# Constant products ahead of fifteen waits of TensorE, and four key projections moved earlier, in a two-layer decoder

**Profile.** The page is one execution under the profiler, slowest core; times in us unless marked ns, Lnnn a source line. Parts: engine busy times, 40 slices in busy tenths (PEclk is TensorE's granted clock), DMA queues, the critical chain, the costliest instruction groups (busy, mean ns, idle before and its releaser), DMA issues.

```text
span 493.3 us, 7123 instructions
## 1 busy us (share of the span) xinstructions
PE 372.2 (75%) x2667; PEld 206.9 (42%) x2667; DVE 278.2 (56%) x579; ACT 213.7 (43%) x360; POOL 124.0 (25%) x118
## 2 busy tenths in 40 slices
PE   2787698889798687978858465579789796789635
PEld 1543334445555133335435224335345373356514
DVE  3755645675574444554455832779875838572242
ACT  2364564455364223545634322336456433745030
POOL 5000000465350000000011600146766333446100
PEclk9998999999999756889987855769999998989655
DMA  8500000100000000001000000000000000000000
GB/s 219 133 2 1 2 1 1 44 1 0 1 3 0 1 0 0 2 1 34 12 1 0 0 1 0 1 0 1 2 1 1 0 2 1 0 1 12 2 0 11
DMA packets 9655, 6.14 MB, mean 12 GB/s; under 512 B 3723, under 2 KB 8726, under 8 KB 9622
## 3 DMA queue, kind: packets, MB, share of 16 engines
q1 hardware_dynamic: 9622, 5.69, 4.4%
HBM read 5.39 MB, written 0.26 MB: 11 GB/s over the span
## 4 chain that ended last, share of the span: by engine, by line
PE 58%; DVE 24%; ACT 8%; issue 8%; POOL 1%; DMA 0%; SPq 0%; DVEq 0%; POOLq 0%
PE ACC L667 7%; PE PS L632 6%; PE PS L583 5%; PE PS L756 5%; PE PS L765 4%; DVE mx L1195 3%; PE PS L800 3%; DVE mxw L1198 3%; PE PS L623 3%; PE PS L653 2%; PE PS L604 2%; PE PS L773 2%; PE PS L611 2%; PE PS L639 2%; PE ACC L697 2%
## 5 line engine op out<-in xcount | busy, mean ns | idle before, releaser
L1198 DVE TENSOR_REDUCE mxw<-PS 128x2 f32<-128x1024 f32 x48 | 58.5, 1221 | 28.6 <-PE PS L611 28.3
L975 ACT ACTIVATE Pc<-PS 128x1024 f32<-128x1024 f32 x48 | 49.1, 1022 | 24.4 <-PE PS L639 23.3
L529 POOL TENSOR_TENSOR Psum<-Pc 128x512 f32<-128x512 f32 x24 | 31.0, 1293 | 108.7 <-ACT Pc L975 108.0
L1195 DVE TENSOR_REDUCE mx<-PS 128x4 f32<-128x1024 f32 x32 | 38.8, 1223 | 34.2 <-PE PS L604 34.2
L667 PE MATMUL ACC<-Pc,V 128*64 128x256 f32 x384 | 52.9, 397 | 0.0
L531 POOL TENSOR_TENSOR Psum<-Psum,Pc 128x512 f32<-128x512 f32 x24 | 30.4, 1268 | 43.8 <-ACT Pc L975 43.5
L975 ACT ACTIVATE Ps<-PS 128x1024 f32<-128x1024 f32 x32 | 32.7, 1022 | 12.0 <-PE PS L623 10.8
L543 POOL TENSOR_TENSOR mid<-mid 128x256 f32<-128x256 f32 x2 | 1.4, 722 | 132.8 <-ACT mid L1078 132.8
L667 PEld LDWEIGHTS ACC<-Pc,V 128*64 128x64 f32 x384 | 23.7, 138 | 24.2 <-issue 16.0
L532 POOL TENSOR_TENSOR Psum<-Psum,Pc 128x512 f32<-128x512 f32 x24 | 30.7, 1278 | 1.9
L632 PE MATMUL PS<-Qhl,Khl_a 64*128 64x256 f16 x384 | 27.8, 279 | 2.0 <-ACT Pc L975 1.0
(11 more groups left out here) (271 smaller groups left out, 747.0 us busy)
## 6 DMA issues: line engine op xcount, KB each, us to landing
Qm<-mrow SPq DMA_DIRECT2D x64, 0.5 KB, 1.7
wq_c<-in_c_Wq_dram SPq DMA_DIRECT2D x1, 512.0 KB, 5.4
spread<-in_c_Wo_dram SPq DMA_DIRECT2D x1, 512.0 KB
Pc<-in_ctx_dram SPq DMA_DIRECT2D x1, 384.0 KB, 4.3
wk_c<-in_c_Wk_dram SPq DMA_DIRECT2D x1, 384.0 KB, 6.4
wv_c<-in_c_Wv_dram SPq DMA_DIRECT2D x1, 384.0 KB, 7.3
csth<-in_const_dram SPq DMA_DIRECT2D x1, 320.0 KB, 4.9
x<-in_x_dram SPq DMA_DIRECT2D x2, 128.0 KB, 2.3
```

The lines of the kernel that those rows point to most:

```text
L529: alone(v.tensor_tensor(t, p[:, :, 0, :], p[:, :, 1, :], ALU.add), "sums_done")
L975: e = A(to, src.rearrange("p a c -> p (a c)"), ACT.Exp, scale=PHASES[name].scale)
L1195: last = v.tensor_reduce(to, src.rearrange("p e (t s) -> p e t s", t=2), AX, ALU.max)
L1198: last = v.tensor_reduce(to, src, AX, ALU.max)
```

**Starting point.**

- median of 3 runs: 492.67 us (491.37 to 494.96)
- the profiled execution's own time: 495.16 us
- its span, first to last instruction: 493.3 us
- mean granted TensorE clock over the span: 0.862 of full
- busy: TensorE, VectorE, ScalarE, GpSimd: 372.2, 278.2, 213.7, 124.0 us

**Reference program.**

```
x = x + attn(ln(x))      # "attn0":  16 heads of 8, self attention (adds its own input too)
x = x + xattn(ln(x),ctx) # "cross0": 8 heads of 64 over the context
x = x + mix(ln(x))       # "mixer":  16 heads of 8; tokens are split in two classes by a
                         #           similarity, each class attends to its own keys;
                         #           5 register tokens attend to both
x = x + delta(ln(x))     # a gated delta rule: a scan over tokens for each head
x = x + xattn(ln(x),ctx) # "cross1": 16 heads of 64 over the context
x = x + ffn(ln(x))       # ternary weights, gelu, layernorm, ternary weights
```

**Change tried.** Two things. First, `WARM` names fifteen jobs of the plan, with a count each, 141 in all. Ahead of such a job TensorE takes the job's PSUM banks and then issues that many products of constants (a 128x128 tile of ones in float16, times the same tile broadcast to 512 columns) into the job's own first bank, which the job then overwrites. Only after them come the job's own waits and its own work. Second, the key projections `K1[0]` to `K1[3]` (u 0 to 3 of cross1), with their `K2`, leave steps 10, 12, 15 and 16 of the mixer's pipeline. `K1[0]` goes into `classes` ahead of `simT` and `cls`, where `V1[3]` was, `V1[3]` goes behind `cls`, and `K1[1]` to `K1[3]` go to steps -7, -5 and -3.

```diff
@@ -183,7 +183,7 @@
 
     ln, ln2, xt = norm(2, 1)
     qt, kq, sim, simT, vs = mixer_front(1)[3:]
-    classes = V1[0] + cross_tail(x0, 1) + ln + V1[1] + V1[2] + ln2 + xt + [qt, sim, kq, vs] + V1[3] + [simT, job("cls", f0)]
+    classes = V1[0] + cross_tail(x0, 1) + ln + V1[1] + V1[2] + ln2 + xt + [qt, sim, kq, vs] + K1[0] + [simT, job("cls", f0)] + V1[3]
 
     two = attentions((f0, 0, -9, 0), (f0, 1, -4, 0))
     qx, rs, rt, rv = registers(0)
@@ -193,8 +193,8 @@
     zT_, out_ = small_tail(f0, 1)
     dp, dg, dn, dt, s0, s1, s2, s3, oT, dl, dl2, yT, dout = delta(0)[3:]
     place_in(two, {
-        -8: V1[4], 1: [qx], 3: [rs], 7: [rt], 10: [rv] + K1[0], 11: [zT, qx_], 12: [out, rs_] + ln + K1[1], 13: ln2 + V1[5], 14: xt,
-        15: [dp, rt_] + K1[2], 16: [dg, dn] + K1[3], 18: [dt]})
+        -8: V1[4], -7: K1[1], -5: K1[2], -3: K1[3], 1: [qx], 3: [rs], 7: [rt], 10: [rv], 11: [zT, qx_], 12: [out, rs_] + ln, 13: ln2 + V1[5], 14: xt,
+        15: [dp, rt_], 16: [dg, dn], 18: [dt]})
     ends = [rv_] + [s0] + K1[4] + [zT_, s1] + V1[6] + [out_] + ln_ + [s2] + K1[5] + [s3] + ln2_ + V1[7] + xt_ + [oT, dl] + K1[6] \
         + [dl2, yT] + K1[7] + [dout] + ln4 + ln24 + xt4
 
@@ -209,6 +209,16 @@
         14: [job("gsum")], 16: [job("tg")], 17: tern[:1], 20: cross_tail(y1, 0) + ln_ + [job("tt")], 21: ln2_, 22: xt_ + tern[1:],
         24: [ff1, job("tt", i=1)], 25: [fl], 26: [fl2], 27: [fT], 28: [job("bt")], 29: [ff2]})
     return head + line(one) + classes + line(two) + ends + line(three) + cross_tail(y1, 1) + feed(1)
+
+
+
+WARM = {
+    job("prep", "mixer", 0, 0): 14,
+    job("turn", "mixer", 0, 0): 4, job("turn", "mixer", 0, 1): 4, job("turn", "mixer", 0, 2): 4,
+    job("rt", "mixer", 0): 6, job("dt", "", 0): 16, job("xt", "", 1, 3): 18, job("yT", "", 0): 12, job("xt", "", 0, 4): 12,
+    job("dt", "", 1): 12, job("sp", "", 1, 1): 5,
+    job("out", "cross1", 1): 6, job("xt", "", 1, 5): 8, job("fT", "", 1): 14, job("ff2", "", 1): 6,
+}
 
 
 INPUTS = {
@@ -669,8 +679,20 @@
                                   start=(kt == 0), stop=(kt == 3), tile_position=(0, 64 * e))
                 last.then_inc(sem("pv_cross"), 1)
 
+            def keep_busy(j):
+
+                if not warm_ready:
+                    pe.wait_ge(sem("ones_set"), 3)
+                    warm_ready.append(True)
+                dst = take(j)
+                for _ in range(WARM[j]):
+                    mm(dst[:, 0, :], ones_h[:], ones_h[:].unsqueeze(1).to_broadcast([P, 4, P]), start=True, stop=True)
+
+            warm_ready = []
             for j in plan:
                 kind, name, b, u, i = j
+                if j in WARM:
+                    keep_busy(j)
                 if kind == "M":
                     maxima(j)
                 elif kind == "S":
```

**Effect.** Faster: a run takes 4.6% less time than it did.

The changed kernel takes 471.23 us (median of 4, 469.79 to 471.92) against 493.81 us (491.37 to 495.4) for the kernel before: a ratio of 0.9543, 95% interval 0.9492 to 0.9593. Its profiled execution took 471.0 us with a span of 469.1 us, at a mean granted clock of 0.964 instead of 0.862.

What follows compares the result with a forecast made beforehand. From 160 us, small-engine chains and TensorE's half-clock work take turns as the bound. -14.6 (clock) -1.5 (first steps) -6 (steps 10 to 16) = -22.1, from 495.16 to 473.1, as median 470.5 us; range 460 to 485.

Steps and rivals of the forecast that it cites:

- the first steps: Mixer's start, to 204 us: early keys mostly use up the TensorE time that full clock frees; -1.5 us.
- steps 10 to 16: Mixer steps that lose four key projections with their copies and low halves: -6 us, bounds -2 and -9.
- the clock's terms: Stretches from 217.4 us to the end, at full instead of half clock: -22.3 us in full, -14.6 taken.
- the -1.5 of 217: Clock gain for the stretch 217.4 to 220.8 us, 3.4 us long at half clock: -1.5 us.
- The two doubts: Waits before `sp` 1 (bank not free) and `out` (idle time not alone) may not hold the clock: 2.0 us left out each.
- signs of being wrong: In the new trace: products of 0.43 us, a named job starting right behind its products, or `out` still at 3.78.
- The products' cost: 141 products ahead of fifteen jobs, 0.215 us each at full clock, all fitting their waits: costed at nothing.
- the bank argument: At `sp` 1: banks turn, so its products no longer follow a bank wait; put at 0, 1.1 us if wrong.
- (1): Rival: the clock still falls in part, a third of the 18.3 us is got; 482.6 us, chance 0.20.
- (2): Rival: products meet a half clock, take 0.43 us and outlast their waits; about 500 us, chance 0.08.
- (3): Rival: the clock is worth next to nothing, only the moved keys' gains remain; 485.2 us median, chance 0.07.
- (4): Rival: products on constants count for less than real ones and do nothing; comes out as (1) or (2).

Runs made afterwards that it cites:

- Experiment 5: Kernel before the change, keys unmoved, with only the last four product groups (34 products): 487.80 us, ratio 0.9839 to the kernel before.
- Experiment 8: Changed kernel with one key projection at step -6 instead of -5: 466.71 us, ratio 0.9405 to the kernel before.
- Experiment 1: Changed kernel with the key projections back where they were, products kept: 472.12 us, ratio 0.9534 to the kernel before.
- experiment 3: Changed kernel with products of one row instead of 128: 498.78 us, ratio 1.008 to the kernel before.
- experiment 10: Kernel with the keys placed apart and products, plus groups at five more jobs and two larger groups: 460.67 us, ratio 0.9309 to the kernel before.
- experiment 4: Changed kernel with keys placed apart (behind the classes, step -7, step 10) and 6 products instead of 14 at `prep`: 461.22 us, ratio 0.9338.

**Why the prediction was right, point by point.**

The forecast was 470.5 us, the result 471.23. The mechanism is the forecast one, but that the number is so close is luck: every term of the sum was off, and the errors offset. In the profiled executions the sum was -22.1 and -24.2 was measured; against what was entered, the first steps were off by +6.3, steps 10 to 16 by -3.7 and the clock's terms by -4.7.

- **The clock's terms**, -22.3 in full, entered as -14.6. Without the -1.5 of 217, which is in the third point, 20.8 in full were entered as 13.4. The stretches that carry them measured -3.1 (forecast -3.3), -4.2 (-5.6), -3.7 (-3.7: the two behind 314) and -7.1 (-8.2, from 461 to the end): 18.1 of 20.8. The two doubts were not needed: the spread of `sp` 1 took 1.04 us instead of 1.87, and `out` 2.05. What is missing in the second stretch has a visible part: of its two key projections one still took 3.43 us. Experiment 5 gives the last four groups 8 us by themselves, against the 8.2 summed.
- **The first steps**, entered as -1.5 for keys and clock together, measured +4.8. The failed step is the hand layout. I counted one low half, between the second unit's reductions, and laid the first unit's two reductions side by side. In the list the third key's low half stands between those as well, behind the first; the second score product waits for it (2.45 us idle), and I had the clock hold there. It did not; between 180 and 197 the mean clock was 0.70. All three groups of the turns ran at half clock (4 in 1.9 us; the forecast had 0.215 each), and the transposes follow right behind them: two of the prediction's signs of being wrong, and true of this stretch. Experiment 8 undoes that one place: 1.4%.
- **Steps 10 to 16**, -6 and the -1.5 of 217 (entered -7.2), measured -10.9, beyond the bound of -9 that I set for the keys' part. Experiment 1 shows part of the reason: with the keys left in these steps `dt` comes at 249.42, so up to there 7.3 us are gained from the products alone, of which up to 4 us can be the shift between traces. I had credited it with nothing of its own; the keys were to use it up. The sum of both parts at `dt` is -6.1 against -9.0 in full.
- **The moved keys** as a whole, forecast at -7.5 (first steps and steps 10 to 16): together with the products their effect isn't to be seen (0.9543 against 0.9534), alone 0.6%.
- **The products' cost.** 0.215 us was right at full clock (14 in 3.19 us with the last one's latency). For `sp` 1 the bank argument was right: in the changed kernel its bank wait is gone, and its products start at 307.06 as soon as the score products in front are issued. But in the code `sp` 1 has no wait of its own behind `take` that is still open, since `sp` 0 waited for the same data. So the five products push the spread back by 1.07 us: the sign of being wrong once more, at about the 1.1 us that the forecast had for the case with a bank wait. VectorE covers it: it is busy with two reductions until 310.4 and reads the spread only then; ScalarE's copy of it (309.21, 0.60 us) has ended before. TensorE, then VectorE, in the changed kernel:

```profile
307.06 1.24 PE L689 MATMUL PS<-ones_h 128*128 128x512 f16 x5
308.13 1.04 PE L893 MATMUL PS<-scratch,csth 128*128 128x256 f16 x8
...
308.03 2.36 DVE L1220 TENSOR_REDUCE mxw<-PS 128x2 f32<-128x1024 f32 x2
310.31 1.28 DVE L1386 TENSOR_TENSOR scratch<-PS,scratch 128x512 f32<-128x512 f32 x2
```

Experiment 1, with the old order of banks, shows the other case, in its timeline: the products come behind the bank wait, on the path.

```profile
309.49 2.29 PE L689 MATMUL PS<-ones_h 128*128 128x512 f16 x5 [2.39 <-DVE mxw L1220]
```

- **The rivals.** (1), a partial fall, happened in several places, the first steps above all, but far more was left than the third of the clock's gain that it counts with. (2) is what experiment 3 is. (3), with the Trainium skill's figure of under 1% for the ramp ("TensorE: Matmul & The Clock Gate", Part 1), is out: products alone give 4.7%. (4) is out: products of ones hold the clock, though they were not compared with products of real data. The classes started 0.8 us later (163.83), as forecast 0.9.

**What to carry to other kernels.**

Where a clock falls in waits, look up what starts the wait, what ends it, and fill just that time with full-size products, behind the bank wait and ahead of the data wait (and check that there is a data wait); half the number lost more than half of the gain here, double the number a third. Before filling with dummies, fill with real work, but ask on each engine's own list what the moved job's other parts now stand between: one 1.2 us operation of VectorE between two that a TensorE job needs together cost 1.4% of this kernel. The best version here has both, 461.2 us (460.7 with five more groups, which isn't apart from it).

**What the runs showed that I had not expected.**

Products of one row leave the clock at 0.50 while TensorE is busy 26.02 of 28 us. Moving four key projections is worth 3 us in one arrangement and 13 in another, with no products in either. And the places of the falls shift from one execution to the next by enough to move a stage's start by 4 us (252.57 against 256.75 with the same instructions ahead), while the runs of the kernel before beside it lie within 1.2% (491.35 to 497.45 us). The five more groups of experiment 10 gave nothing measurable, and its profiled execution has the same mean clock, 0.981, as that of experiment 4: falls went from one place and grew in another. Why they did is open.
